# Slot loads in batches on GpSimd, one transpose of h, and shared sums stored before the routed adds

## What was changed

The transposes of the two halves of h become one DMA. The slot loads leave the SyncE queue: GpSimd loads and scales them in eight batches of up to six tiles. The dispatch keeps at most six scatters in flight, by one semaphore for each of six places. The shared sums of tiles 0 to 11 are added to the rows in place in `acc`, stored to `xbuf` by two DMAs from the ScalarE queue, and the first routed add waits for both; the final load of those rows then has the full sum, and the add for them on GpSimd is gone. The final load begins with the last batch, and the output of the first two batches is made from the loaded tile (`fin`).

```diff
+FLIGHT = 6
+SLOTS = [(a, min(a + 6, RTILES)) for a in range(0, RTILES, 6)]
...
+        def landed(scatters, m):
+            return 16 * len(range(m, scatters, FLIGHT))
+
+        def total(q):
+            return fin if q < 2 else acc
...
             def turn_h(i, b):
-                for q in range(2):
-                    if q == 0 and not (isinstance(i, int) and i < 2):
-                        wait_apart(sp, s_yd, i - 1)
-                    wait_apart(sp, s_hlo, i * 2 + q + 1)
-                    sp.dma_start_transpose(hhT[b][:, q].rearrange("p z c n -> p (z c) n"),
-                                           hsp[b][:, q].rearrange("p z n -> p (z n)")).then_inc(s_hT16[b][q], 16)
+                if not (isinstance(i, int) and i < 2):
+                    wait_apart(sp, s_yd, i - 1)
+                wait_apart(sp, s_hlo, i * 2 + 2)
+                sp.dma_start_transpose(hhT[b].rearrange("p q z c n -> p (q z c) n"),
+                                       hsp[b].rearrange("p q z n -> p (q z n)")).then_inc(s_hT16[b], 16)
...
             def load_slots(t, b):
                 turn_x(t + SH1, b, dbuf[bass.ds(t * XT, XT), 0:HX // 2].bitcast(F16))
-                if not (isinstance(t, int) and t < 2):
-                    wait_apart(sp, s_wy, t - 1)
-                sp.dma_start(slot[:, bass.ds(t, 1), :], dbuf[bass.ds(t * XT, XT), ROW_ID:ROW_W + 1]
-                             .rearrange("p (o n) -> p o n", o=1)).then_inc(s_sl[b], 16)
...
+            def shared_out(lo, hi):
+                for k in (hi - 2, hi - 1):
+                    act.wait_ge(s_y[k % 2], y_done(k))
+                AC.dma_start(xbuf[lo * XT:hi * XT, :].rearrange("(k p) n -> p k n", p=XT),
+                             acc[:, lo:hi, :]).then_inc(s_ao, 16)
...
             for i in range(SH1, SH1 + 4):
                 step(i, i % 2, True)
+                if i == SH1:
+                    shared_out(0, SH1 // 2)
                 if i >= SH1 + 2:
                     y_out(i - 2, i % 2, reused=False)
+                if i == SH1 + 2:
+                    shared_out(SH1 // 2, SH1)
...
-                if chosen:
+                if chosen or t < SH1:
                     m = V.scalar_tensor_tensor(out=row, in0=bank[6 + b][:, 0:C], scalar=shc[:, Y_S:Y_S + 1],
-                                               in1=fin[:, t, :], op0=ALU.mult, op1=ALU.add)
+                                               in1=fin[:, t, :] if chosen else row, op0=ALU.mult, op1=ALU.add)
...
-                if i == SH2 + 4:
-                    finish(0)
+            finish(0)
             finish(1)
...
                 for k in range(lo, hi):
+                    n = c * SHT + k
+                    if n >= FLIGHT:
+                        pool.wait_ge(s_scat[n % FLIGHT], landed(n, n % FLIGHT))
...
+                if t == 0:
+                    pool.wait_ge(s_ao, 32)
                 PO.indirect_dma_start(xbuf[:, :], bass.IndirectOffsetOnAxis(ap=slot[:, t, 0:1].bitcast(I32), axis=0),
                                       yy[:, t % 2, :], None, compute_op=ALU.add).then_inc(s_yo[t % 2], 16)
...
+            def load_slots(c):
+                lo, hi = SLOTS[c]
+                PO.dma_start(slot[:, lo:hi, :], dbuf[lo * XT:hi * XT, ROW_ID:ROW_W + 1]
+                             .rearrange("(t p) n -> p t n", p=XT)).then_inc(s_sl[c], 16)
+
+            def slot_scales(c):
+                lo, hi = SLOTS[c]
+                pool.wait_ge(s_sl[c], 16)
+                PO.tensor_tensor(slot_ys[:, lo:hi], slot[:, lo:hi, 1], sct[:, Y_S, lo:hi], ALU.mult).then_inc(s_wy, hi - lo)
...
             for t in range(RTILES):
-                pool.wait_ge(s_sl[(SH1 + t) % 2], 16 * (t // 2 + 1))
-                PO.tensor_tensor(slot_ys[:, t:t + 1], slot[:, t, 1:2], sct[:, Y_S, t:t + 1],
-                                 ALU.mult).then_inc(s_wy, 1)
-                if t > 0:
-                    store_slots(t - 1)
-            store_slots(RTILES - 1)
+                if t % 6 == 2:
+                    if t // 6 + 2 < len(SLOTS):
+                        load_slots(t // 6 + 2)
+                    if t // 6 + 1 < len(SLOTS):
+                        slot_scales(t // 6 + 1)
+                store_slots(t)
...
+            load_chosen(2)
             load_chosen(0)
-            pool.wait_ge(s_f[0], 16)
-            load_chosen(2)
-            add_chosen(*BATCHES[0])
-            pool.wait_ge(s_f[2], 16)
-            load_chosen(1)
             for k in range(BATCHES[2][0], FUSED):
                 pool.wait_ge(s_y[(RTILES + k) % 2], y_done(RTILES + k))
+            pool.wait_ge(s_f[2], 16)
             add_chosen(BATCHES[2][0], FUSED)
-            pool.wait_ge(s_f[1], 16)
-            add_chosen(*BATCHES[1])
+            load_chosen(1)
```

More of the change, by code:

```diff
@@ L322, in build_program @@
         s_mark = sem("second_choice_marked")
-        s_scat = [sem(f"rows_dispatched{r}") for r in range(4)]
+        s_scat = [sem(f"rows_dispatched{m}") for m in range(FLIGHT)]
         s_xl = [sem(f"x_in{i}") for i in range(2)]
@@ L329, in build_program @@
         s_h = sem("h_ready")
-        s_hT16 = [[sem(f"h_transposed{b}{q}") for q in range(2)] for b in range(2)]
+        s_hT16 = [sem(f"h_transposed{b}") for b in range(2)]
         s_x32 = sem("early_rows_in")
@@ L335, in build_program @@
         s_h16 = sem("rows_split")
-        s_sl = [sem(f"slots_in{b}") for b in range(2)]
+        s_sl = [sem(f"slots_in{c}") for c in range(len(SLOTS))]
         s_hhi = sem("h_hi")
@@ L344, in build_program @@
         s_wy = sem("slot_scales")
+        s_ao = sem("shared_rows_out")
         s_f = [sem(f"chosen_rows_in{i}") for i in range(3)]
@@ L551, in _ @@
             turn_h(SH1 - 2, SH1 % 2)
-            for (c, lo, hi), done in zip(RUNS, s_scat):
-                sp.wait_ge(done, 16 * (hi - lo))
+            for m in range(FLIGHT):
+                sp.wait_ge(s_scat[m], landed(2 * SHT, m))
             load_slots(0, SH1 % 2)
@@ L565, in _ @@
                 sp.dma_start(out[lo * XT:hi * XT, :].rearrange("(k p) n -> p k n", p=XT),
-                             acc[:, lo:hi, :]).then_inc(s_fo, 16)
+                             total(q)[:, lo:hi, :]).then_inc(s_fo, 16)
             sp.wait_ge(s_fo, 16 * len(NORMS))
@@ L739, in D @@
             def D(i, b, off, summing=False):
-                for q in range(2):
-                    pe.wait_ge(s_hT16[b][q], (i - b) * 8 + 16)
+                pe.wait_ge(s_hT16[b], (i - b) * 8 + 16)
                 if not (isinstance(i, int) and i < 2):
@@ L963, in h_hi @@
                     if not (isinstance(i, int) and i < 2):
-                        act.wait_ge(s_hT16[b][q], (i - b) * 8)
+                        act.wait_ge(s_hT16[b], (i - b) * 8)
                     wait_apart(act, s_h, i * 2 + q + 1)
@@ L978, in final_norm @@
                 lo, hi = NORMS[q]
+                rows = total(q)
                 act.wait_ge(s_fnm, q + 1)
                 for k in range(lo, hi):
-                    m = AC.activation(acc[:, k, :], acc[:, k, :], ACT.Identity, scale=frs[:, k:k + 1],
+                    m = AC.activation(rows[:, k, :], rows[:, k, :], ACT.Identity, scale=frs[:, k:k + 1],
                                       bias=fnm[:, k:k + 1])
@@ L1445, in finish @@
                 lo, hi = NORMS[q]
-                if q < 3:
-                    dve.wait_ge(s_fa, (1, 3, 2)[q])
+                rows = total(q)
+                if q < 2:
+                    dve.wait_ge(s_f[q], 16)
+                elif q == 2:
+                    dve.wait_ge(s_fa, 1)
                 if q > 1:
@@ L1451, in finish @@
                 for k in range(lo, hi):
-                    V.bn_stats(fstats[:, k, :], acc[:, k, :]).then_inc(s_fst, 1)
+                    V.bn_stats(fstats[:, k, :], rows[:, k, :]).then_inc(s_fst, 1)
                 for k in range(lo, hi):
@@ L1560, in dispatch @@
                 for k in range(lo, hi):
+                    n = c * SHT + k
+                    if n >= FLIGHT:
+                        pool.wait_ge(s_scat[n % FLIGHT], landed(n, n % FLIGHT))
                     PO.indirect_dma_start(dbuf[:, :], bass.IndirectOffsetOnAxis(ap=pos[:, c, k:k + 1], axis=0),
-                                          h16_raw[:, k * HW:(k + 1) * HW], None).then_inc(s_scat[r], 16)
+                                          h16_raw[:, k * HW:(k + 1) * HW], None).then_inc(s_scat[n % FLIGHT], 16)
             def second_choice(r):
                 c, lo, hi = RUNS[r]
-                pool.wait_ge(s_scat[r], 16 * (hi - lo))
+                for m in range(FLIGHT):
+                    pool.wait_ge(s_scat[m], landed(c * SHT + hi, m))
                 PO.tensor_copy(h16_w[:, lo:hi], wgt[:, 1, lo:hi]).then_inc(s_mark, 1)
@@ L1581, in store_slots @@
                 pool.wait_ge(s_y[(SH1 + t) % 2], y_done(SH1 + t))
+                if t == 0:
+                    pool.wait_ge(s_ao, 32)
                 PO.indirect_dma_start(xbuf[:, :], bass.IndirectOffsetOnAxis(ap=slot[:, t, 0:1].bitcast(I32), axis=0),
```

(15 more changed lines are left out.)

## The computation

```python
h = tok_embed(x)
h = layernorm(h + attention(h))
# the FFN
scores = sqrt(softplus(flat @ gate_w))
_, indices = top_k(scores + gate_bias, 2)
weights = take_along_axis(scores, indices, axis=1)
weights = weights / clip(weights.sum(axis=-1, keepdims=True), 1e-06)
y = expert(flat, w1s, w2s, w3s)                  # shared
routed = einsum('etd,te->td', out_e, combine)    # silu(min(x W1, 10)) * clip(x W3) @ W2, per expert
h = layernorm(h + y + routed)
```

## The kernel as it stood

| | |
|---|---|
| time, median of 3 runs | 641.58 us (638.41 to 642.58) |
| profiled execution: time | 639.73 us |
| profiled execution: span | 637.9 us |
| TensorE matmul busy | 533.3 us (84%) |
| VectorE / ScalarE / GpSimd busy | 436.2 / 344.8 / 209.4 us |
| hardware DMA queue, share of 16 engines | 48.2% |
| chain that ended last, by engine | PE 44%, DMA 11%, POOL 11%, issue 11%, DVE 8%, SPq 7%, ACT 6% |

### Profiler output for the unedited kernel

One profiled execution on the slowest core, in us unless ns is written; L12 is line 12 of the kernel. 1 busy time (PEld: TensorE's weight loads), 2 busy tenths in 40 slices (PEclk: granted clock), 3 DMA queues, 4 the chain that ended last, 5 costly groups with the idle time before them and its releaser, 6 DMA issues.

```text
span 637.9 us, 14576 instructions
## 1 busy us (share of the span) xinstructions
PE 533.3 (84%) x4086; PEld 395.6 (62%) x4087; DVE 436.2 (68%) x1009; ACT 344.8 (54%) x591; POOL 209.4 (33%) x206
## 2 busy tenths in 40 slices
PE   8899999899999757748771988988899988988963
PEld 7777878787787745326441655656666656666642
DVE  0376878778797954877892665666666666666794
ACT  2776586877769633573431454444544444445534
POOL 3002414232240530303875033323333333332334
PEclk9999899998999857788986899999999999999996
DMA  8334356362642630664764576666666666668994
GB/s 322 139 102 158 102 165 200 115 203 71 209 149 79 194 86 19 162 103 96 165 155 115 96 96 105 117 114 115 111 117 110 113 112 110 116 115 119 133 189 137
DMA packets 170203, 83.47 MB, mean 131 GB/s; under 512 B 141296, under 2 KB 165904, under 8 KB 169024
## 3 DMA queue, kind: packets, MB, share of 16 engines
q1 hardware_dynamic: 161712, 72.03, 48.2%
q0 software_dynamic: 8464, 11.12, 10.1%
HBM read 32.36 MB, written 18.76 MB: 80 GB/s over the span
## 4 chain that ended last, share of the span: by engine, by line
PE 44%; DMA 11%; POOL 11%; issue 11%; DVE 8%; SPq 7%; ACT 6%; ACTq 1%; POOLq 0%; DVEq 0%
PE bank L734 13%; DMA arena<-dbuf 7%; PE bank L583 7%; POOL dbuf L1561 6%; SPq L499 5%; PE bank L750 4%; PE bank L661 3%; PE bank L598 3%; PE bank L610 3%; PE bank L622 3%; POOL xbuf L1582 3%; PE bank L673 2%; DMA W<-xbuf 2%; DMA arena<-W 1%; PE bank L676 1%
## 5 line engine op out<-in xcount | busy, mean ns | idle before, releaser
L734 PE MATMUL bank<-W,arena 128*128 (+1 forms) x1220 | 219.4, 337 | 53.5 <-DMA arena<-dbuf 25.6
L734 PEld LDWEIGHTS bank<-W,arena 128*128 128x128 f16 x1220 | 120.0, 100 | 141.1 <-issue 64.3
L1582 POOL DMA_INDIRECT xbuf<-arena,slot x43 | 67.0, 1559 | 167.9 <-ACT arena L974 160.9
L1273 DVE TENSOR_SCALAR arena<-bank,sct 128x384 f32<-128x384 f32 x86 | 58.2, 677 | 81.7 <-PE bank L734 81.5
L750 PE MATMUL bank<-W,arena 128*128 (+1 forms) x1098 | 104.9, 251 | 7.0 <-issue 6.5
L750 PEld LDWEIGHTS bank<-W,arena 128*128 128x128 f16 x1098 | 91.6, 100 | 21.2 <-issue 12.2
L958 ACT ACTIVATE arena<-bank,sct 128x384 f32<-128x384 f32 x86 | 49.9, 580 | 94.4 <-PE bank L734 94.4
L1276 DVE SCALAR_TENSOR_TENSOR arena<-arena 128x384 f32<-128x384 f32 x122 | 71.1, 583 | 9.6 <-ACT arena L958 5.4
L1525 POOL TENSOR_TENSOR rout<-rl,phalf 96x24 f32<-96x24 f32 x8 | 34.2, 4276 | 93.8 <-DVE rl L1165 93.8
L583 PE MATMUL bank<-arena,par 128*96 128x288 f32 x192 | 62.2, 416 | 0.5 <-ACT arena L858 0.5
L1561 POOL DMA_INDIRECT dbuf<-arena,pos x36 | 39.3, 1090 | 31.2 <-DVE pos L1364 20.6
(11 more groups left out here) (170 smaller groups left out, 819.7 us busy)
## 6 DMA issues: line engine op xcount, KB each, us to landing
arena<-xT SPq DMA_DIRECT2D x8, 864.0 KB, 4.7
stage<-w_all SPq DMA_DIRECT2D x9, 768.0 KB, 4.5
stage<-w_all SPq DMA_DIRECT2D x5, 1344.0 KB, 7.4
dbuf<-arena SPq DMA_DIRECT2D x6, 924.0 KB, 9.7
W<-w_all SPq DMA_DIRECT2D x4, 1344.0 KB, 7.2
xbuf<-arena SPq DMA_DIRECT2D x8, 216.0 KB, 5.1
arena<-xbuf SPq DMA_DIRECT2D x3, 576.0 KB, 5.7
W<-xbuf POOLq DMA_DIRECT2D x3, 576.0 KB, 5.7
```

The source lines that it names most:

```text
L734: m = pe.matmul(bank[2 * k + n][:, 0:I // 2], xT16[:, b, lo, tail, :], W16[:, bass.ds(off + at + col, I // 2)], start=(z == 0), stop=(z == ...
L1273: V.tensor_scalar(up[:, part], bank[2 + n][:, 0:I // 2], hi, lo, ALU.min, ALU.max).then_inc(s_up, 1)
L1582: PO.indirect_dma_start(xbuf[:, :], bass.IndirectOffsetOnAxis(ap=slot[:, t, 0:1].bitcast(I32), axis=0), yy[:, t % 2, :], None, compute_op= ...
```

## Timing with the edit

Change in run time: -2.9%.

The changed kernel takes 622.07 us (median of 10 runs, 619.07 to 628.38) against 641.15 us (10 runs, 636.8 to 642.84) of the kernel before: a ratio of 0.9712, with a 95% interval of 0.9675 to 0.9748. The ratio comes from the fast runs alone (the run of 628.38 us was in a slower state), so it is not quite that of the two medians. The profiled execution took 619.04 us, of which 617.2 us are span.

The account below looks back on a forecast made before the run. The prediction took late transposes from a full SyncE queue to bound the routed stage. Its terms: 641.6 - 25 (routed tiles) - 4 (tail) + 2 (stores) = 614.6 us, rounded to 614, range 602 to 631 us.

Parts of the forecast that it names:

- The routed stage waits for transposes that a full queue issues late, because of the slot load: Routed stage, 43 tiles in 237.60 us: TensorE waits for transposed rows; slot loads hold SyncE until GpSimd scales earlier slots.
- The routed tiles come down to about 4.95 us, which gives 43 x 0.58 = 25 us: Routed stage: tiles go from 5.53 us to about 4.95 us, nearer the shared tiles' 4.73 us, saving 25 us.
- One transpose of h instead of two shortens the queue: SyncE queue: one of two h transposes, which together hold it 2.54 us, goes away; counted within the 25 us.
- The tail gives 4 us: Tail: the 2.72 us GpSimd add goes and the last rows load first, sparing VectorE a wait; about 4 us saved.
- The stores of shared sums cost 2 us: First scatter: it waits for two stores of shared sums; with two tiles of slack, a charge of 2 us.
- The dispatch stays as it is: Dispatch before the routed stage: expected to stay unchanged, with no gain or cost in the sum.
- The strongest way to the other side, that one transpose twice as long keeps the queue busy: Routed stage: x and h land half a microsecond later per tile, costing 21 us, about 659 us; chance of slower 0.05.

## Afterwards

### Why the prediction was right, and where a step was too large

Main cause. The change made the kernel faster chiefly because the slot loads left the SyncE queue. In the kernel before, each load of a routed tile's row numbers waited in that queue until GpSimd had scaled earlier slots, which came after a scatter, and the transposes behind it went out late: inside the routed stage TensorE waited 12.6 us, in 15 waits, for transposed x, and after the change not once. With the slot loads moved, h still turned by two transposes and the rest of the change in place, the routed stage fell from 237.6 to 227.3 us and the kernel took 0.978 of the time before (0.971 to 0.985). With h turned by one transpose and the slot loads left in the queue the time was the same (0.9994, 0.9966 to 1.0021), and the queue's waits for scaled slots grew from 15.2 to 58.3 us. No run moved the slot loads with nothing else; that the other parts of the change give the stage nothing is read from the traces.

- *The routed stage waits for transposes that a full queue issues late, because of the slot load.* Right, as above. After the change the queue waits for the engines, and TensorE for no transposed rows past the first tile.
- *The routed tiles come down to about 4.95 us, which gives 43 x 0.58 = 25 us.* The mechanism was right and this term too large: they came down to 5.13 us, and the stage gave 16.8 us. The step that failed was to take the pace of shared tiles, 4.73 us, as what is left once the queue is free. A routed tile differs from a shared one in TensorE's own stream as well: it reads its weight offset twice, works with it in registers, and runs in a loop of four. With a constant offset, which leaves out the choice of the expert's weights, the stage was 206.4 us, 14.4 us less than in the changed kernel, without a gap; with the loop written out 214.9 us, 5.9 us less. The trace of the kernel before had the sign of it: 8.9 us of "issue" in 18 gaps stood ahead of up matmuls, where no DMA was waited for. This term accounts for 8.2 us of forecast gain that did not come.
- *One transpose of h instead of two shortens the queue.* It was named as part of the same 25 us, and for another reason than the one found. It gave 6.5 us beside the moved slot loads, but not by an earlier landing of x or h: with a constant offset the stage had 204.9 us with two transposes and 206.4 us with one. With two, more of TensorE's offset reads are slow, 0.425 us in the mean against 0.350 us, and two reads on 43 tiles make up the 6.5 us; tile by tile, the time lost is that of the longer reads. So of the 16.8 us only 10.3 came by the way that was forecast, and it was luck that the rest came by another.
- *The tail gives 4 us.* It gave 3.4 us: the last load and the addition behind it left the chain, which goes now from TensorE straight to VectorE's statistics and ScalarE's norm; a new gap ahead of the last shared tile, which starts 0.9 us later than the pace, took some of it back.
- *The stores of shared sums cost 2 us.* They cost nothing that shows: the first scatter waited, and the ones behind it caught up within five tiles, at 4.1 to 4.3 us each at first. With a constant offset and the same stores every routed tile behind the first took 4.73 to 4.74 us.
- *The dispatch stays as it is.* Right: the first routed tile starts 0.5 us earlier, at 349.97 us.
- *The strongest way to the other side, that one transpose twice as long keeps the queue busy.* It did not come: a single transpose of h held the queue 1.27 to 1.44 us in the steady stage, against 2.5 to 2.6 us for the two of before. (Its 659 us also leave out the 2 us that the forecast charges for the stores.)

The forecast of 614 us (its terms add up to 614.6) was 8 us under the measured 622.07 us, inside its range of 602 to 631 us. That the pace of the routed tiles alone missed by about as much, 8.2 us, is partly chance: the 2 us for the stores that did not show and the 0.5 us of an earlier start work against it, and the profiled executions, in which the parts were measured, lie 20.7 us apart (639.73 and 619.04 us) where the medians lie 19.1 us apart.

### What to carry to other kernels

A small load in a queue that works in order costs what its wait costs, and everything behind it pays; ask of each entry which chain it waits for, and move the one whose chain is longest to a queue that has slack. When a wait is taken away, don't forecast the pace of a neighbouring loop: list what this loop's instruction stream has that the neighbour's has not (reads of tables, register arithmetic, a loop's turn), because that is what the stage runs into next. A part of a change that gives nothing alone can give 1% behind another part (one transpose of h: 639.26 against 639.9 us alone, 622.07 against 628.64 us with the slot loads moved), so the parts are judged one at a time on the end that already has the other.

### What the runs showed of the hardware

- TensorE's sequencer reads one table entry in 0.30 us at best. With h turned by two transposes issued back to back it took 0.61 to 0.64 us where the read fell on the start of the second (22 of 60 reads). Reads longer than 0.4 us stand in the other traces too: 14 of 63 with one transpose, up to 0.57 us, and 26 of 65 with the loop written out, up to 0.69 us. The Trainium skill, "DMA: Bandwidth & Descriptors", section "Latency and other measured facts", puts the floor of such a load at about 600 ns and says that the compiler unrolls it four times to spread its cost; here the floor is half of that, and 600 ns is what a slow read takes. Why a transpose slows the read was not tried.
- A transpose of 1536 columns holds the SyncE queue for 1.27 to 1.44 us, one of half as many for 1.21 us: the time in the queue goes by the number of transposes far more than by their width. The Trainium skill, "DMA: Bandwidth & Descriptors", section "DMA Transpose (X-bar)", says that the plain transpose can be issued from SyncE or ScalarE only; this trace has all of them on SyncE. The change lightened that queue by fewer transposes and by loads moved elsewhere.
- Gaps of 0.02 to 0.74 us in TensorE's stream, 4% of the stage's chain or about 9 us of "issue", were worth 14.4 us of a 220.8 us stage. A gap costs more than its own length: the same 20 matmuls behind one take 3.42 us in the chain, against 3.25 us where there is none.
